# Structure features as three columns of the message product, split with nodes on partitions and turned, with a new order of loads and work

## What was changed

The weight of the structure features becomes three more columns beside the message weight, so that one product of whole fp32 numbers gives the message and s with nodes on partitions, in two halves in two banks. VectorE adds the bias, squares and sums s, and writes for each node two rows of 15 numbers (s, minus half its square and ones, as high, low and high parts). TensorE turns them with four transposes, ScalarE copies the two sides out of PSUM, and the distance products contract over 15 rows; their exponent is scaled by 2. The six small loads go before adjacency and x of the first graph, and x before adjacency. Every bank is assigned anew, with the waits that follow from that, and the order in `turn` changes on TensorE, VectorE, ScalarE and GpSimd. The diff is cut: of the new orders it shows TensorE's and parts of the others.

```diff
-        A_BANK = (1, 0, 7, 4)
-        H_BANK = (0, 2, 5, 1)
-        LIN_BANK = (0, 6, 4)
-        AGG_BANK = (1, 0)
-        S_BANK, CONV1_BANK = 2, 5
-        ODD_BANK, EVEN_BANK = 7, 5
-        DIST_BANK = (0, 2, 0, 3)
-        NMP_BANK = 5
-        GRU_BANK = (4, 6, 1)
-        HN_BANK, X3_BANK = 3, 6
-        HX_BANK = (6, 0)
-        EI_BANK, GUARD_BANK, MEAN_BANK = 3, 6, 2
-        ALL_BANK = (3, 1)
-        HEAD_BANK = (2, 4, 6, 5)
+        A_BANK = (1, 1, 7, 3)
+        H_BANK = (7, 0, 5, 5)
+        LIN_BANK = (6, 0)
+        MSG_BANK = (4, 6)
+        AGG_BANK = (5, 0)
+        SIDE_BANK, CONV1_BANK = 7, 1
+        ODD_BANK, EVEN_BANK = 3, 2
+        DIST_BANK = (0, 6, 1, 4)
+        NMP_BANK = 2
+        GRU_BANK = (6, 4, 0)
+        HN_BANK, X3_BANK = 7, 0
+        HX_BANK = (5, 7)
+        EI_BANK, GUARD_BANK, MEAN_BANK = 6, 0, 5
+        ALL_BANK = (4, 2)
+        HEAD_BANK = (6, 3, 3, 1)
...
-        wT = sb("wT", [P, 3, P])
+        wT = sb("wT", [P, 2, P])
+        w_ms = sb("w_ms", [P, D + SE])
...
-        w_se_pad = sb("w_se_pad", [P, P])
-        w_se_hi = sb("w_se_hi", [P, P], F32R)
-        w_se_lo = sb("w_se_lo", [P, P], F32R)
-        neg_sq = sb("neg_sq", [64, P], F32R)
-        hot = sb("hot", [P, 3])
-        bse = sb("bse", [P, 1])
-        left_sc = sb("left_sc", [P, 2])
-        right_sc = sb("right_sc", [P, 2])
+        bseB = sb("bseB", [P, SE])
...
-        right_f = sb("right_f", [P, N])
-        s_sq = right_f
-        left = sb("left", [P, N], F32R)
-        right = sb("right", [P, N], F32R)
-        sq_parts = right[0:64, :]
+        V = SE + 1
+        K_SIDE = 3 * (V + 1)
+        v5 = sb("v5", [P, T, V + 1])
+        s_sq = sb("s_sq", [P, T, SE])
+        sq_sum = sb("sq_sum", [P, T])
+        sides = sb("sides", [P, T, 64], F32R)
+        side_l = sides[:, :, 0:K_SIDE].rearrange("p t (g v) -> p t g v", v=V + 1)
+        side_r = sides[:, :, 32:32 + K_SIDE].rearrange("p t (g v) -> p t g v", v=V + 1)
+        left = sb("left", [K_SIDE, N], F32R)
+        right = sb("right", [K_SIDE, N], F32R)
...
             def fetch(q, b):
+                sp.dma_start(x_in[b][:, :, :], x_v[q]).then_inc(x_loaded[b], 16)
                 sp.dma_start(a_nat[:, :, :], adj_v[q]).then_inc(a_loaded, 16)
-                sp.dma_start(x_in[b][:, :, :], x_v[q]).then_inc(x_loaded[b], 16)
-
-            fetch(0, 0)
...
             load_light(alphaB[:, :], alpha.partition_broadcast(P))
+            fetch(0, 0)
+
...
-            sp.wait_ge(set_pool, 1)
-            for q in range(3):
-                load(bse[32 * q:32 * q + SE, :], b_se.unsqueeze(1))
+            load(bseB[:, :], b_se.partition_broadcast(P))
...
             def turn(g):
+                if there(g + 1):
+                    norm(0, g + 1)
                 if there(g - 2):
                     third_part(g - 2)
                 if there(g):
...
-            def square_s(q):
...
+            def take_sides(q):
+                act.wait_ge(sides_turned, q + 1)
                 act.wait_ge(dist, 4 * q)
-                act.activation(sq_parts[:, :], bank(S_BANK)[0:64, :], ACT.Square, bias=bse[0:64, 0:1])
-                act.activation(s_sq[32:64, :], bank(S_BANK)[32:64, :], ACT.Square, bias=bse[32:64, 0:1]
-                               ).then_inc(s_sq_ok, 1)
-
-            def sides(q):
...
-            def sides_hi(q):
...
+                act.activation(left[:, :], bank(SIDE_BANK)[0:K_SIDE, :], ACT.Copy).then_inc(lr_ok, 1)
+                act.activation(right[:, :], bank(SIDE_BANK)[32:32 + K_SIDE, :], ACT.Copy).then_inc(lr_ok, 1)
...
-                act.activation(ker[:, j % 2, :], bank(DIST_BANK[j]), ACT.Exp).then_inc(ker_ok, 1)
+                act.activation(ker[:, j % 2, :], bank(DIST_BANK[j]), ACT.Exp, scale=2.0).then_inc(ker_ok, 1)
...
-            def do_s(q):
...
-            def do_sq(q):
...
+            def do_msg(q, i):
+                pe.wait_ge(hT_ok[2], q + 1)
+                if i == 0:
+                    if there(q - 2):
+                        pe.wait_ge(bf_ok, 2 * q - 3)
+                    elif past(q):
+                        pe.wait_ge(update_ok, q)
+                    if first(q):
+                        pe.wait_ge(set_dve, 9)
+                if i == 1:
+                    if there(q + 1):
+                        pe.wait_ge(t0_ok, q + 2)
+                    elif there(q - 2):
+                        pe.wait_ge(sf_ok, 4 * q - 7)
+                for t in range(2):
+                    c = slice((2 * i + t) * P, (2 * i + t + 1) * P)
+                    ins = pe.matmul(bank(MSG_BANK[i])[:, t * (D + SE):(t + 1) * (D + SE)], hT2[q % 2][:, c], w_ms[:, :],
+                                    start=True, stop=True, skip_group_check=True)
+                ins.then_inc(msg_lin, 1)
+
+            def turn_sides(q):
+                pe.wait_ge(side_ok, 2 * (q + 1))
+                if there(q + 1):
+                    pe.wait_ge(aT_ok, 4 * q + 7)
+                elif past(q):
+                    pe.wait_ge(ghn_ok, q)
+                for t in range(T):
+                    ins = pe.transpose(bank(SIDE_BANK)[0:48, t * P:(t + 1) * P], sides[:, t, 0:48].bitcast(F32), ident[:, :])
+                ins.then_inc(sides_turned, 1)
...
                     do_nmp(g - 1)
                 if there(g):
                     aggregate(1, g)
-                if first(g):
-                    turn_weights(2)
                 if there(g - 1):
                     do_gru_hn(g - 1)
                     do_gru_h(g - 1, 1)
                     do_gru_n(g - 1, 2)
-                if there(g + 1):
-                    turn_a(g + 1, 1)
-                if there(g - 1):
                     do_gru_n(g - 1, 0)
+                if first(g):
+                    turn_weights(2)
+                if there(g - 1):
+                    do_gru_c(g - 1, 0)
                     do_gru_n(g - 1, 1)
-                if there(g - 2):
-                    do_head(g - 2, 0)
-                if there(g - 1):
-                    do_gru_c(g - 1, 0)
                     do_gru_c(g - 1, 1)
                     do_gru_c(g - 1, 2)
-                if there(g + 1):
+                if there(g - 2):
+                    do_head(g - 2, 0)
+                if there(g + 1):
+                    turn_h(0, g + 1)
+                if there(g - 2):
+                    do_head(g - 2, 1)
+                    do_all(g - 2, 0)
+                if there(g + 1):
+                    turn_a(g + 1, 1)
+                    linear(0, g + 1)
                     turn_a(g + 1, 2)
-                if there(g - 2):
-                    do_head(g - 2, 1)
-                if there(g + 1):
-                    turn_h(0, g + 1)
-                if there(g - 2):
-                    do_all(g - 2, 0)
                 if there(g):
                     turn_h(2, g)
+                if there(g + 1):
+                    turn_a(g + 1, 3)
+                if there(g - 1):
+                    turn_x3(g - 1)
                 if there(g - 2):
                     do_all(g - 2, 1)
-                if there(g + 1):
-                    linear(0, g + 1)
-                    turn_a(g + 1, 3)
-                if there(g - 1):
-                    turn_x3(g - 1)
                 if first(g):
                     set_up_done()
                 if there(g):
-                    do_s(g)
-                    linear(2, g)
+                    do_msg(g, 0)
+                if there(g - 2):
+                    do_head(g - 2, 2)
+                if there(g):
+                    do_msg(g, 1)
                     do_conv1(g)
+                if there(g + 1):
+                    aggregate(0, g + 1)
+                if there(g):
+                    turn_sides(g)
+                    do_conv2(g, range(0, 6))
+                if there(g - 1):
+                    turn_h(3, g - 1)
+                if there(g):
+                    do_dist(g, 0)
+                if there(g - 2):
+                    do_head(g - 2, 3)
+                if there(g):
+                    do_conv2(g, range(8, 9))
+                    do_conv2(g, range(6, 7))
+                    do_dist(g, 1)
+                if there(g - 1):
+                    do_hx(g - 1, 0)
+                    do_hx(g - 1, 1)
+                if there(g):
+                    do_conv2(g, range(9, 11))
                 if first(g + 1):
                     turn_weights(0)
-                if there(g - 2):
-                    do_head(g - 2, 2)
-                if there(g):
-                    do_sq(g)
-                if there(g + 1):
-                    aggregate(0, g + 1)
-                if there(g):
-                    do_conv2(g, range(0, 6))
-                if there(g - 2):
-                    do_head(g - 2, 3)
-                if there(g):
-                    do_dist(g, 0)
-                if there(g - 1):
-                    turn_h(3, g - 1)
-                if there(g):
-                    do_conv2(g, range(8, 9))
```

(224 more changed lines are left out.)

341 lines of the change are left out of this document (124 added, 217 removed).

## The program it belongs to

```python
# h: (512, 128) for each graph, h = relu(layernorm(x))
s = h @ w_se.T + b_se                       # w_se is (3, 128)
sq = sum(s * s, axis=-1)
dist = sq[:, None] + sq[None, :] - 2.0 * s @ s.T
A = exp(-dist) * adj
msg = relu(h @ w_msg.T + b_msg)
x_nmp = A @ msg
x_conv = relu(bn2(conv17(relu(bn1(conv1(h))))) + h)
gi = concat(x_conv, x_nmp) @ w_ih.T + b_ih
gh = h @ w_hh.T + b_hh
r, z = sigmoid(gi_r + gh_r), sigmoid(gi_z + gh_z)
x = x + (1 - z) * tanh(gi_n + r * gh_n) + z * h
```

## Where the time went without the edit

| what | value |
|---|---|
| time, median of 3 runs | 833.11 us (832.98 to 835.36) |
| time of the profiled execution | 835.68 us |
| span of the profiled execution | 833.9 us |
| granted TensorE clock, mean | 0.979 |
| PE busy | 771.4 us (93%) |
| DVE busy | 677.1 us (81%) |
| ACT busy | 523.4 us (63%) |
| POOL busy | 453.9 us (54%) |
| busy in the 50 us from 360 | PE 50.00, DVE 44.34, ACT 34.23, POOL 31.19 us |
| busy in the 15 us from 0 | PE 3.81, DVE 2.08, ACT 5.45, POOL 4.31 us |
| busy in the 34 us from 800 | PE 11.64, DVE 24.14, ACT 5.33, POOL 14.42 us |
| first instruction of PE | at 9.56 us, after a wait for the load of alpha |
| waits of PE, largest | 14.3 us in 4 waits for the masks S of DVE (L1769), 9.6 us for the load of alpha, 6.2 us for h_light of ACT (L656) |
| left and right sides on DVE (L1626, two lines, and L1599) | 0.68 us each, 16 times each |
| passes of ACT for the sides (L723, L724, L731, L733, L739, L741) | 0.68 to 0.79 us each, 16 times each |

### Profiler output for the unedited kernel

One profiled execution on the slowest core, in us unless ns is written; L12 is line 12 of the kernel. 1 busy time (PEld: TensorE's weight loads), 2 busy tenths in 40 slices (PEclk: granted clock), 3 DMA queues, 4 the chain that ended last, 5 costly groups with the idle time before them and its releaser, 6 DMA issues. The chain is left out here.

```text
span 833.9 us, 22329 instructions
## 1 busy us (share of the span) xinstructions
PE 771.4 (93%) x8104; PEld 689.5 (83%) x8104; DVE 677.1 (81%) x1569; ACT 523.4 (63%) x1140; POOL 453.9 (54%) x506
## 2 busy tenths in 40 slices
PE   3679999999999999999999999999999999999734
PEld 2568789899898989899898989899898989877624
DVE  1645769888988989888988989888988989887866
ACT  3364767666766767666766767666766767555321
POOL 2135354666657374656657474666557474645343
PEclk9899999999999999999999999999999999999957
DMA  6220111103021212103021212103021210101010
GB/s 178 64 64 1 64 52 65 53 16 108 8 76 53 77 52 78 52 19 110 4 77 52 77 53 77 53 18 110 3 78 51 79 52 15 52 15 52 15 51 26
DMA packets 39300, 45.90 MB, mean 55 GB/s; under 512 B 4245, under 2 KB 22616, under 8 KB 39064
## 3 DMA queue, kind: packets, MB, share of 16 engines
q1 hardware_dynamic: 39192, 44.48, 17.1%
HBM read 40.15 MB, written 4.33 MB: 53 GB/s over the span
## 5 line engine op out<-in xcount | busy, mean ns | idle before, releaser
L1769 DVE SCALAR_TENSOR_TENSOR S<-nei,hx,adj_on 128x512 bf16<-128x512 f32 x256 | 179.2, 760 | 0.3 <-PE psum L1329 0.3
L1094 PEld LDWEIGHTS psum<-g,aT 128*128 128x128 f32 x1024 | 119.2, 193 | 12.5 <-issue 12.5
L1094 PE MATMUL psum<-g,aT 128*128 128x128 f32 x1024 | 122.3, 278 | 1.5 <-DVE g L1574 1.5
L1329 PEld LDWEIGHTS psum<-gp,S 128*128 128x128 bf16 x3072 | 99.4, 98 | 25.1 <-issue 22.2
L1329 PE MATMUL psum<-gp,S 128*128 128x66 bf16 x3072 | 105.7, 194 | 15.1 <-DVE S L1769 14.3
L995 PE MATMUL psum<-c_hi,w_hi 128*128 128x258 f32 (+2 forms) x320 | 100.3, 313 | 0.6 <-DVE c_lo L1606 0.6
L997 PE MATMUL psum<-c_hi,w_lo 128*128 128x258 f32 (+2 forms) x320 | 95.7, 299 | 0.0
L996 PE MATMUL psum<-c_lo,w_hi 128*128 128x258 f32 (+2 forms) x320 | 95.3, 298 | 0.0
L516 POOL TENSOR_TENSOR ln_rs<-ln_ve,half_pow 128x4 f32<-128x4 f32 x64 | 91.1, 1423 | 0.0
L554 POOL TENSOR_TENSOR ker_kadj<-ker_kadj,aT 128x512 f32<-128x512 f32 x48 | 65.4, 1380 | 6.3 <-ACT ker_kadj L756 6.1
L575 POOL TENSOR_TENSOR gp<-gf,gp 128x1056 bf16<-128x1056 f32 x16 | 35.5, 2220 | 57.9 <-ACT gp L829 57.9
(11 more groups left out here) (211 smaller groups left out, 2122.6 us busy)
## 6 DMA issues: line engine op xcount, KB each, us to landing
a_nat<-in_adj_dram SPq DMA_DIRECT2D x16, 1024.0 KB, 6.0
nei<-row_dram SPq DMA_DIRECT2D x64, 256.0 KB, 3.7
x_in<-in_x_dram SPq DMA_DIRECT2D x16, 256.0 KB, 6.2
out_dram<-fm SPq DMA_DIRECT2D x16, 256.0 KB, 2.6
ker_kadj<-in_L_gnn_conv_w_dram SPq DMA_DIRECT2D x1, 1088.0 KB
rz<-in_L_gnn_w_ih_dram SPq DMA_DIRECT2D x1, 384.0 KB
row_dram<-eh SPq DMA_DIRECT2D x16, 8.0 KB
gf<-in_L_gnn_w_hh_dram SPq DMA_DIRECT2D x1, 192.0 KB
```

Source lines behind the costliest of these rows:

```text
L1094: ins = pe.matmul(bank(at)[:, t * P:(t + 1) * P], aT[b][:, j, t * P:(t + 1) * P], g[:, j, :], start=(j == 0), stop=(j == T - 1), skip_grou ...
L1329: ins = pe.matmul(dst, S[i % 2][:, j, tn * P:(tn + 1) * P], gp[p][:, j, i, :, :].rearrange("p s c -> p (s c)"), start=(j == 0 and p == 0), ...
L1769: ins = dve.scalar_tensor_tensor(out=S[i % 2][:, j, :], in0=nei[:, i, :], scalar=hx[:, j, D + i:D + i + 1], in1=adj_on[b][:, j, :], op0=AL ...
```

## Measured

New time over old: 1.0152, so slower.

The changed kernel took 846.83 us (median of 4 runs, 846.49 to 848.29) against 833.05 us before, a ratio of 1.0152 with a 95% interval of 1.0132 to 1.0171: slower by 1.5%, where 821 us was forecast. The profiled execution has a span of 846.5 us, 12.6 us more than before, at a mean granted clock of 0.978.

The account below looks back on a forecast made before the run. The prediction took TensorE to bound the kernel where the change acts. From 833.1 us it subtracted 10.5 for the turns and 2.5 at the start, about 820 us, and predicted 821 us, range 813 to 831.

Parts of the forecast that it names:

- TensorE's work sets the turn in the middle of the run: Middle of the run: TensorE busy 50.00 of 50 us without waits, so a graph's turn, about 46.9 us, sums its work.
- the products for s and the squares (1.20 us) against four transposes and three columns (0.48 us) give back 0.7 us a turn: TensorE, per graph: 0.78 and 0.42 us removed, 0.44 and at most 0.04 added; 10.5 us over some 15 graphs.
- the distance products keep their 512 columns, so they cost the same with fewer rows: Distance products on TensorE, each graph: fewer rows at unchanged 512 columns were claimed to leave their cost the same.
- the longer chain of small passes on VectorE could come late: Each turn: late sides and new order and banks make TensorE wait 1.3 us, about 840 us; chance of slower 0.09.
- its slack: VectorE, per graph: three passes exchanged for about nine small ones, much the same sum, so 5.7 us of slack should survive.
- the new order of loads is worth about 0 at the start: Start: TensorE's first gap, until 9.56 us, shortens with small loads first, but adjacency lands later; counted about 0.
- the first aggregation, moved ahead of the turned weights, comes 2 to 3 us sooner: Start: first aggregation, at 24.77 behind turned weights begun at 21.98, goes ahead on the second layer's chain; 2 to 3 us.
- the end stays as it was: End of the run, where VectorE's masks set the pace: left unchanged in the forecast.

## Looking back

### Why the prediction was wrong

The cause of the slower kernel is the row count of the distance products. The change cut the contraction of four products per graph from 128 rows to 15. With that undone alone (the two sides padded with zeros to 128 rows, everything else as changed) the kernel took 826.2 us instead of 846.8; with the cut made alone in the old kernel, which leaves out part of the exponents' sum, it took 857.6 us. The kernel before took 835.5 us beside these two and 833.1 beside the changed kernel. A turn of the pipeline is 46.84 us before, 47.44 after, 45.96 with the padding, and 48.27 in the old kernel with the cut.

Point by point:

- That TensorE's work sets the turn in the middle of the run: held. It is busy without a gap in both kernels, and what moved the turn was time on TensorE.
- That the products for s and the squares (1.20 us) against four transposes and three columns (0.48 us) give back 0.7 us a turn: held in the sum, and partly by luck. The three columns cost 0.13 us (0.94 against 0.81) where at most 0.04 was counted, and the transposes 0.36 where 0.44 was. The groups together gave 0.71 us; with the 128-row distance products the whole turn fell by 0.88 us, which is 11.3 us over 13 steady turns, where 10.5 were counted over some 15.
- That "the distance products keep their 512 columns, so they cost the same with fewer rows": this is the step that failed. Each cost 0.37 us more on average, 1.48 us a turn, some 21 us in the run (span 846.5 us against 825.2 with 128 rows). About 0.2 of the 0.4 us in the stretch that was read line by line lies in the product's own step, the rest in the step into it and in that of the product behind it, so that taps, transposes and the product for hx seemed slower. The trace shows how: the weights of a product with 128 rows begin to load as the product ahead starts; those of a product with 15 rows, and those of the next one with 128, begin only as their own product starts. The loss is about the time of these two loads, 0.18 + 0.19 us (0.39 us measured at three of the four places in a turn), and 0.28 us was lost at the fourth, where the second load takes 0.10 us. Over 64 such products the loader was idle for 10.6 us, before for none. Why fewer rows keep the load from going ahead is not shown. The old profile held a warning: the one old product over 64 rows took a step of 0.42 us for 512 columns, where split and distance products of the same width over 128 rows took 0.23 to 0.32. It was not a plain one, as the products of adjacency with the message, over 128 rows and in whole fp32, took 0.44 us each. The prediction used that number as the gain from removing it and did not ask why it was so large.
- The Trainium skill, page "TensorE: Matmul & The Clock Gate", section "LDWEIGHTS (loading the stationary operand)", says that the time of a weight load goes by its columns and not by its rows; the trace agrees, 181 ns for 15 rows and 190 for 128. The Trainium skill, page "TensorE: Matmul & The Clock Gate", section "Why this matters for your kernels", says that a single matmul over 32 rows takes as long as one over 128. In a stream of products, by the starts of neighbours, this doesn't hold here: with 32 rows the turn stayed at 47.40 us against 45.96 with 128, and the measurement decides.
- That the longer chain of small passes on VectorE could come late, the way to the other side that was named, with about 840 us: it did not in the steady turns. With the chain in place and 128 rows the turn is the shortest of all, and VectorE is busy for 41.84 us of the 50 us from 360 in the changed kernel (44.34 before), so its slack was there as forecast. The time went up for a reason that was not on the list.
- That the new order of loads is worth about 0 at the start, a shorter first gap of TensorE against later adjacency: it cost 3.4 us. The gap did shorten, from 9.56 to 8.86 us, but adjacency of the first graph reached ScalarE at 13.5 us and not at 6.0, and with the old loads put back on top of the padding the kernel took 822.7 us instead of 826.2.
- That the first aggregation, moved ahead of the turned weights, comes 2 to 3 us sooner: it started at 24.53 against 24.77 us, because late adjacency ate the gain. With the old loads and the rest of the change it started at 21.74, 3.0 us sooner. That is the size that was counted, though no run moves this aggregation alone; the two effects of the start were not independent.
- That the end stays as it was: the last two turns and the tail grew by 2.4 us, and by 3.3 us with the padding. The one large new wait of TensorE in it is 5.2 us for ScalarE's normalised h of the last layer. No run isolates the orders of the end, so that remains read from the trace only.

So the forecast of 821 us lies near the kernel without these two losses, 822.7 us; the real one carried some 21 us in the row count and 3.4 in the loads. That nearness is in part luck. Against the kernel before, the one without the losses reaches the first full turn 4.1 us sooner, saves 11.4 us in 13 turns and loses 3.0 us at the end, where 2.5, 10.5 and 0 were counted.

### What to carry to other kernels

When TensorE runs product after product with its loads hidden, look at the rows of a product as well as at its columns: one with fewer rows among full ones lost the overlap of its own load and of the next one here, and zeros up to 128 rows were free (distance products 1.10 us a turn before, 1.09 with the padding). Ask of a row that is dearer than its neighbours of the same width why it is so before booking it as a gain. Busy share doesn't show this loss; the starts of neighbouring instructions and the idle time of the weight loader do. And at the start, load first what the longest chain needs: six small loads and x ahead of adjacency gave TensorE its first product 0.7 us sooner and cost the kernel 3.4 us.

### What the runs showed of the hardware

A weight load over 15, 32 or 64 rows, between products over 128, did not begin with the product ahead as a load over 128 rows does (0.12 us before its own product among the split passes), but with its own product, and so did the load that followed. Against 128 rows this cost 0.36 to 0.37 us on average for each product of 512 columns, with 15 and with 32 rows alike, at a granted clock of 1.00. The 64-row case is read from the old trace alone, as no run widens that product.

At the start of the changed kernel, the aggregation of the second layer took 5.86 us for 32 products that took 3.81 us before. The stretch from 44 to 47 us has these rows, before and then after (stretch, its length, busy time and count of PE, PEld, DVE, ACT and POOL, granted clock, DMA share, GB/s):

```profile
44.00:47.00 3.00, 3.00 (x29) 3.00 (x28) 0.67 (x1) 1.66 (x4) 0.55 (x2) 1.00 0.00 0
```

```profile
44.00:47.00 3.00, 3.00 (x16) 3.00 (x16) 2.11 (x2) 0.36 (x1) 0.00 (x0) 0.50 0.00 0
```

The granted clock is 1.00 (2.4 GHz) before and 0.50 (1.2 GHz) after, and TensorE gets 16 products done where it did 29. Ahead of this both kernels had let TensorE idle for more than 6 us, until 37.1 us before and 37.7 after, and the granted clock had fallen to 0.50 at about 33.9 us in both. It was back at 1.00 from about 40.8 us before and 47.5 after; in the kernel with 128 rows and the old loads from about 43.3. By starts this aggregation took 3.65, 5.69 and 5.02 us. So 2.0 of the 2.8 us by which the changed kernel is behind at the end of this aggregation were lost in it, at the lower clock. The old loads brought back 0.6 us of that (5.02 against 5.60 us, both with 128 rows). Why the clock rose later was not tried.
